# Swin attention on two 7x7 windows at a time: scores on 32x64 tiles, sums as columns of the value product, reciprocals once per strip by DMA

## The chip, the cores and the metric

The kernel runs on one Trainium2 chip with 8 cores. Each core computes 2 of the 16 images and no core waits for another. The metric is the device time of the slowest core in microseconds (us); lower is better.

## What is computed

A small vision tower: a patch embedding to a 56 x 56 grid of tokens with 64 channels, two Swin blocks, four linear-attention layers on 3137 tokens, and a mixture of experts. The change touches the attention of the two Swin blocks. Cut to that:

```
xw = window_partition(layernorm(x))             # 64 windows of 7x7 = 49 tokens per image
q, k, v = xw @ qkv_w.T + qkv_b                  # 8 heads of 8 channels
attn = softmax((q * 8**-0.5) @ k.T + rel_pos_bias + mask)    # 49 x 49 per head
x = x + proj(attn @ v)
x = x + ffn(layernorm(x))
```

The second block shifts the grid by 3 and masks across the image's edge. Everything is float32.

## The kernel before

All activations lie with 2 images x 64 channels on the 128 partitions and tokens along the columns. A Swin block has 8 strips of 8 windows; a strip is 392 columns (`STRIP`), a window 49 (`WIN`). The program is written out by hand for every engine: each has one loop over slots, each slot issues its operations in a fixed order, and semaphores (`sa["s"]`, `sa["add"]`, ...) hold an engine until its operand is there. Queues are strictly in order, so an operation behind a waiting one waits too. TensorE (PE) multiplies, ScalarE (ACT) evicts and takes exponentials, VectorE (DVE) adds bias and takes maxima, GpSimd (POOL) builds head blocks and subtracts, SyncE (SP) issues DMAs.

`swin_attention` (L623) handles one window of both images per slot `i`, 64 of them (`NG`) and 10 more to drain:

- Scores (L684): queries stand block-diagonally by image in `qbd`, so that one full-array product gives 128 rows (image, query). The moving operand `kbd` holds the window's keys once per head, cleared elsewhere by `headmask` (POOL, L874). A float32 product is issued as two passes, so every matmul counts twice in the profile. Scores alternate between PSUM banks 1 and 2.
- Softmax: DVE scales and adds the bias (L834) and takes the maximum per head (L838); POOL subtracts (L879); ACT writes the exponentials to `prob` (L767), heads 64 columns apart.
- Turning: four PE transposes (L692) per window into banks 3 and 4, evicted by ACT to `probT` (L780).
- Values: for four windows at a time PE makes values (L731), ACT stores them in `vb` (L790), even heads on the upper partitions, odd ones on the lower, and zeros elsewhere.
- Output: eight products per window on four 32-column tiles (L748) give the weighted values, and four products with a matrix of ones, `sums` (L753), give the softmax's sum beside each. Banks 6 and 7 take two windows each. DVE takes the reciprocals (L852) and multiplies (L857).
- Per strip: Q (L701), K (L705) and the projection (L723) share bank 0; POOL adds the projection to the residual stream (L886).

Behind the last strip the second layer norm (L228, L247, L268) and the feed-forward (L380, L389) follow. Ahead of the scores, POOL sets two rows of every normalised strip (L281, L283).

The functions that the diff touches:

## Time and profile before

| | |
|---|---|
| three timed runs | 911.84, 911.9 and 916.3 us, median 911.9 |
| span of the profiled execution (slowest core) | 912.4 us |
| spans of the eight cores | 905.4 to 912.4 us, mean granted clock 0.976 to 0.984 |
| busy: PE, ACT, DVE, POOL | 839.8, 595.1, 572.2, 386.7 us |
| the two attention stages, first scores to the end of the last projection | 54.5 to 201.0 and 241.7 to 387.2 us |

The profiled execution has no time of its own beside its span; it lies 0.5 us over the median of the timed runs. Lines such as L684 are lines of the kernel. "PEld" is the loading of weights, which overlaps PE. Busy times of single groups may overlap each other, since PE starts a product before the one before it has left the array; what a group costs on PE is better read from the chain of waits, which goes from start to start.

### The profile page before, as it was taken

How to read it: one execution, taken by the hardware profiler on the slowest of the kernel's cores; microseconds unless marked ns; L12 is line 12 of the kernel's file. 1: busy time of each engine (PE TensorE's matmuls, PEld its weight loads, DVE VectorE, ACT ScalarE, POOL GpSimd, SP SyncE). 2: the span in 40 equal slices, each digit the busy share in tenths (PEclk: the TensorE clock that was granted, in tenths of full speed). 3: DMA queues.
4: the chain of work that ended last, by engine and by line, in shares of the span. 5: the costliest groups of instructions: out<-in, count | busy, mean ns of one | idle time of the engine just before them, and what ended most of it. 6: DMA issues, size and time to landing. Idle time of an engine off the chain costs nothing.

```text
span 912.4 us, 19993 instructions; the slowest of 8 cores (905.4 to 912.4 us)
## 1 busy us (share of the span) xinstructions
PE 839.8 (92%) x7587; PEld 473.2 (52%) x7587; DVE 572.2 (63%) x1027; ACT 595.1 (65%) x1188; POOL 386.7 (42%) x464
## 2 busy tenths in 40 slices
PE   6989999999899999999899989989998997788994
PEld 3446666654466666545574476357447633433442
DVE  4458888883588888836675558167546837363332
ACT  1466766677766766686677677767766677455662
POOL 2077788840678788503060033006003400154663
PEclk9989999999999999999999999999999999799998
DMA  3160000000000000000100000000000000454871
GB/s 77 12 173 2 2 3 3 2 2 1 1 2 3 2 3 3 2 1 1 48 1 1 1 1 1 1 1 2 1 1 1 1 1 1 80 118 95 170 154 38
DMA packets 28179, 23.06 MB, mean 25 GB/s; under 512 B 18021, under 2 KB 26853, under 8 KB 27926
## 3 DMA queue, kind: packets, MB, share of 16 engines
q1 hardware_dynamic: 27694, 21.70, 10.8%
q8 instruction: 62, 1.02, 0.5%
q14 instruction: 31, 0.25, 0.1%
q10 hardware_dynamic: 392, 0.09, 0.0%
HBM read 19.82 MB, written 1.81 MB: 24 GB/s over the span
## 4 chain that ended last, share of the span: by engine, by line
PE 76%; DVE 8%; ACT 6%; issue 3%; POOL 3%; SPq 1%; DMA 1%; POOLq 0%; DVEq 0%; ACTq 0%
PE bank L684 10%; PE bank L228 8%; PE bank L389 8%; PE bank L380 7%; PE bank L692 5%; PE bank L748 4%; PE bank L1578 4%; PE bank L1587 4%; PE bank L1152 3%; PE bank L1066 2%; PE bank L731 2%; PE bank L753 2%; PE bank L1141 2%; PE bank L1163 2%; PE bank L1283 2%
## 5 line engine op out<-in xcount | busy, mean ns | idle before, releaser
L879 POOL TENSOR_TENSOR ssb<-ssb,smax 128x392 f32<-128x392 f32 x128 | 107.8, 842 | 56.1 <-DVE smax L838 56.1
L767 ACT ACTIVATE prob<-ssb 128x392 f32<-128x392 f32 x128 | 69.0, 539 | 93.9 <-POOL ssb L879 91.8
L684 PE MATMUL bank<-kbd,qbd 128*128 128x392 f32 x256 | 120.3, 555 | 3.0 <-issue 3.0
L874 POOL TENSOR_TENSOR kbd<-ksb,headmask 128x392 f32<-128x392 f32 x128 | 108.3, 847 | 0.9 <-ACT ksb L808 0.9
L247 ACT ACTIVATE rs<-bank,rows 128x396 f32<-128x396 f32 (+1 forms) x128 | 74.2, 591 | 49.6 <-PE bank L228 45.6
L228 PE MATMUL bank<-KS,spread 128*128 128x396 f32 (+1 forms) x240 | 97.4, 529 | 8.1 <-ACT KS L241 2.8
L1243 POOL TENSOR_TENSOR qs<-raw,qm 99x512 f32<-99x512 f32 x16 | 17.2, 1076 | 206.2 <-DVE qm L1213 206.2
L852 DVE RECIPROCAL rcp<-bank 128x196 f32<-128x196 f32 x64 | 88.3, 1379 | 17.5 <-PE bank L753 17.0
L1645 ACT ACTIVATE hid<-bank,mv 128x396 f32<-128x396 f32 x128 | 65.2, 592 | 34.4 <-PE bank L1578 34.4
L1666 DVE SCALAR_TENSOR_TENSOR pos<-bank,mv,KS 128x396 f32<-128x396 f32 x64 | 39.9, 629 | 71.9 <-PE bank L1587 62.1
L692 PEld LDWEIGHTS bank<-ident,prob 128*128 128x128 f32 x512 | 63.5, 141 | 40.9 <-issue 23.0
L380 PE MATMUL bank<-XN,w1p 64*128 64x396 f32 (+1 forms) x384 | 75.8, 520 | 5.8 <-ACT hid L409 3.5
L409 ACT ACTIVATE hid<-bank,lv 128x396 f32<-128x396 f32 x128 | 63.3, 610 | 21.8 <-PE bank L380 21.7
L692 PE MATMUL bank<-ident,prob 128*128 128x128 f32 x512 | 77.2, 273 | 0.0
L780 ACT ACTIVATE probT<-bank 128x512 f32<-128x512 f32 x128 | 74.3, 582 | 2.3 <-PE bank L692 1.5
L838 DVE TENSOR_REDUCE smax<-ssb 128x8 f32<-128x392 f32 x128 | 71.8, 561 | 4.4
L1680 POOL TENSOR_TENSOR pos<-pos 128x396 f32<-128x396 f32 x56 | 57.3, 1024 | 40.7 <-DVE pos L1666 36.1
L228 PEld LDWEIGHTS bank<-KS,spread 128*128 128x128 f32 x240 | 42.7, 196 | 57.3 <-ACT KS L241 16.6
L418 DVE SCALAR_TENSOR_TENSOR Y<-bank,lv,Y 128x396 f32<-128x396 f32 x32 | 20.2, 630 | 73.8 <-PE bank L389 73.8
L380 PEld LDWEIGHTS bank<-XN,w1p 64*128 64x128 f32 x384 | 33.0, 186 | 48.0 <-issue 20.4
L1587 PE MATMUL bank<-hid,mw 128*64 128x396 f32 x256 | 51.9, 526 | 4.9 <-DVE pos L1666 4.9
L1578 PE MATMUL bank<-XN,w1e 64*128 64x396 f32 x256 | 52.7, 531 | 0.0
(214 smaller groups left out, 1632.6 us busy)
## 6 DMA issues: line engine op xcount, KB each, us to landing
KS<-moe_weights SPq DMA_DIRECT2D x128, 99.0 KB, 3.5
lw<-in_lin_w SPq DMA_DIRECT2D x4, 512.0 KB, 10.4
pos<-in_positions SPq DMA_DIRECT2D x1, 1584.0 KB, 10.5
out<-raw SPq DMA_DIRECT2D x14, 99.0 KB
tw<-in_tok_w SPq DMA_DIRECT2D x2, 512.0 KB, 5.3
rel<-in_rpb_rev SPq DMA_DIRECT2D x49, 3.1 KB, 2.5
mw<-in_moe_w SPq DMA_DIRECT2D x1, 520.0 KB
w1f<-in_moe_w SPq DMA_DIRECT2D x1, 512.0 KB
```

The costliest lines, as they stand in the source:

```text
L228: pe.matmul(banks[var_banks[k % NV]][:, 0:width], spread[:, :], square_of(k), start=True, stop=True).then_inc(s_var, 1)
L247: act.activation(rs[:, (it * CH + k) % RS, 0:width], banks[var_banks[k % NV]][:, 0:width], ACT.Abs_reciprocal_sqrt, bias=eps).then_inc(s_r ...
L380: pe.matmul(up_bank(n + h)[:, 0:width], w1p[r, it, j * P:(j + 1) * P], XN[r, k * width:(k + 1) * width], start=True, stop=True).then_inc(s ...
L389: last = pe.matmul(banks[4 + k % 2][h * C:(h + 1) * C, 0:width], w2[:, j * C:(j + 1) * C], hid[:, 4 * (k % 3) + 2 * j + h, 0:width], start ...
L684: pe.matmul(banks[1 + i % 2][:, 0:HEADS * WIN], qbd[:, (i // NW) % 2, i % NW, :], kbd[:, i % 4, :, :], start=True, stop=True).then_inc(sa[ ...
L692: last = pe.transpose(banks[3 + g % 2][:, j * P:(j + 1) * P], prob[:, g % 3, 2 * j:2 * j + 2, :], ident[:, :])
L780: act.activation(probT[:, g % 2, :, :].rearrange("p a b -> p (a b)"), banks[3 + g % 2][:, :], ACT.Copy).then_inc(sa["tev"], 1)
L852: dve.reciprocal(rcp[:, q % 2, :], o[:, 4 * WIN:8 * WIN]).then_inc(sa["rcp"], 1)
L874: pool.tensor_tensor(kbd[:, g % 4, :, :], k.unsqueeze(1).broadcast_to([P, HEADS, WIN]), headmask[:, :].unsqueeze(2).broadcast_to([P, HEADS ...
L879: pool.tensor_tensor(ssb[:, i % 3, :, :], ssb[:, i % 3, :, :], smax[:, i % 3, :].unsqueeze(2).broadcast_to([P, HEADS, WIN]), ALU.subtract) ...
L1578: pe.matmul(banks[UP[i % 4]][:, 0:CW], w1e[r, e * P:(e + 1) * P], XN[r, k * CW:(k + 1) * CW], start=True, stop=True).then_inc(sm["up"], 1)
L1587: last = pe.matmul(banks[4 + m % 2][h * C:(h + 1) * C, 0:CW], mw[:, MW["w2"] + e * C:MW["w2"] + (e + 1) * C], hid[:, (2 * m + h) % 8, :], ...
```

## The change

Two neighbouring windows (a unit) are handled per slot: 32 units (`UNITS`) and 8 slots to drain.

- Scores: the 128 channels are cut into four groups of 32 (four heads of one image). Each group and each of the two windows is a product on a tile of 32 rows and 64 columns, 196 columns wide (four heads of 49 keys), with one PSUM bank per row group and one half of the partitions per window. Score rows are then (window, query), and the 16 heads of both images stand side by side. The queries need no block-diagonal form (`qsb`); `kbd` is half as wide per window.
- The scores of a unit fill banks 1 to 4, the turned weights banks 5 and 6, the output bank 7, and Q, K, values and the projection share bank 0. Each is there once, where the scores, the transposes and the output had two buffers.
- Exponentials are written in place into `ssb`, from which the transposes read; `prob` is gone.
- `vb` gets a constant column of ones per head, so the value product gives the sums as rows 16 and 17 of each group of 32. The `sums` products are gone.
- The unnormalised output goes to `oraw`. Once per strip, SP gathers the sums by four DMAs to 128 partitions, DVE takes one reciprocal of 49 columns, SP stores it to DRAM and spreads it by eight DMAs over the partitions of each head, and DVE multiplies the whole strip.

The order of a slot on PE changes too: scores, value product, values, transposes, then Q, K or the projection. The diff, cut to its core:

```diff
         ident = sb("ident", [P, P])
         bdmask = sb("bdmask", [P, P])
-        banks = [ctx.enter_context(nc.psum_tensor(f"bank{i}", [P, 512], F32)) for i in range(8)]
+        psum = ctx.enter_context(nc.psum_tensor("bank", [P, 8, 512], F32))
+        banks = [psum[:, i, :] for i in range(8)]
...
+UPS, UNITS = NW // 2, NW * NW // 2
+TWOQ, TPU = HEADS // 2, HEADS * WIN
 bias = sbt("bias", [P, 4, HEADS * WIN])
-qbd = sbt("qbd", [P, 2, NW, P])
+qsb = sbt("qsb", [P, 2, STRIP])
 ksb = sbt("ksb", [P, 2, STRIP])
-kbd = sbt("kbd", [P, 4, HEADS, WIN])
-probT = sbt("probT", [P, 2, 4, P])
-osb = sbt("osb", [P, 2, 2, STRIP])
-ssb = sbt("ssb", [P, 3, HEADS, WIN])
-smax = sbt("smax", [P, 3, HEADS])
-prob = sbt("prob", [P, 3, HEADS, C])
-vb = sbt("vb", [P, 8, 2, HEADS // 2, QUAD])
-rcp = sbt("rcp", [P, 2, 4 * WIN])
+kbd = sbt("kbd", [P, 4, TWOQ, 2 * WIN])
+ssb = sbt("ssb", [P, 3, 2 * HEADS, C])
+smax = sbt("smax", [P, 3, 2 * HEADS])
+probT = sbt("probT", [P, 2, 2 * TPU])
+vb = sbt("vb", [P, 2, 4, 2, HEADS // 2, QUAD])
+oraw = sbt("oraw", [P, 2, 2, STRIP])
+osb = sbt("osb", [P, 2, STRIP])
+totals = sbt("totals", [P, WIN])
+rcp = sbt("rcp", [P, WIN])
+rspread = sbt("rspread", [P, 2, STRIP])
+rd = nc.dram_tensor("swin_reciprocals", (HEADS, 2 * NW, WIN), F32, kind="Internal").ap()
...
-        for m in (qbd[:, :, :, :], prob[:, :, :, :], vb[:, :, :, :, :]):
-            pool.memset(m, 0.0).then_inc(s_tc, 1)
-        pool.wait_ge(s_tc, 3)
+        pool.memset(rspread[:, :, :], 1.0).then_inc(s_tc, 1)
+        pool.memset(ssb[:, :, :, :], 0.0).then_inc(s_tc, 1)
+        pool.memset(vb[:, :, :, :, :, :], 0.0).then_inc(s_vz, 1)
+        pool.wait_ge(s_vz, 1)
+        for e in range(2):
+            ones = vb[e * C:(e + 1) * C, :, :, :, :, 2 * HD + e].rearrange("p a w h j -> p (a w h j)")
+            pool.memset(ones, 1.0).then_inc(s_tc, 1)
+        pool.wait_ge(s_tc, 4)
...
-    SLOTS = NG + 10
+    SLOTS = UNITS + 8
+    score_banks = psum[:, 1:5, 0:TWOQ * WIN]
+    prob_banks = psum[:, 5:7, :].rearrange("p h (x n) -> p h x n", n=C)[:, :, :, 0:WIN]
+
+    def queries_at(i):
+        return i // UPS + 1 if i % UPS == 0 and i // UPS + 1 < NW else None
+
+    def keys_at(i):
+        return i // UPS + 1 if i % UPS == 1 and i // UPS + 1 < NW else None
+
+    def values_at(i):
+        return i // 2 if i % 2 == 0 and 0 <= i < UNITS else None
+
+    def projection_at(i):
+        s, r = divmod(i - 11, UPS)
+        return s if r == 0 and 0 <= s < NW else None
+
+    def values_bank_free(pe, i):
+
+        if i % UPS == 0 and i >= 12:
+            pe.wait_ge(sa["pev"], at("pev", NW, (i - 12) // UPS))
+        elif i % UPS == 2 and i // UPS + 1 < NW:
+            pe.wait_ge(sa["kev"], at("kev", NW, i // UPS + 1))
+        elif i:
+            pe.wait_ge(sa["vev"], at("vev", UNITS // 2, i // 2 - 1))
+        else:
+            pe.wait_ge(sa["kev"], at("kev", NW, 0))
...
-            if 0 <= i < NG:
+            if 0 <= i < UNITS:
                 if i == 0:
                     pe.wait_ge(s_xn, norms * CH + CH)
-                pe.wait_ge(sa["kbd"], at("kbd", NG, i))
-                if i % NW == 0:
-                    pe.wait_ge(sa["qev"], at("qev", NW, i // NW))
-                if i >= 2:
-                    pe.wait_ge(sa["add"], at("add", NG, i - 2))
-                pe.matmul(banks[1 + i % 2][:, 0:HEADS * WIN], qbd[:, (i // NW) % 2, i % NW, :],
-                          kbd[:, i % 4, :, :], start=True, stop=True).then_inc(sa["s"], 1)
-            g = i - 3
-            if 0 <= g < NG:
-                pe.wait_ge(sa["exp"], at("exp", NG, g))
-                if g >= 2:
-                    pe.wait_ge(sa["tev"], at("tev", NG, g - 2))
-                for j in range(4):
-                    last = pe.transpose(banks[3 + g % 2][:, j * P:(j + 1) * P],
-                                        prob[:, g % 3, 2 * j:2 * j + 2, :], ident[:, :])
+                pe.wait_ge(sa["kbd"], at("kbd", UNITS, i))
+                if i % UPS == 0:
+                    pe.wait_ge(sa["qev"], at("qev", NW, i // UPS))
+                if i >= 1:
+                    pe.wait_ge(sa["add"], at("add", UNITS, i - 1))
+                for w in range(2):
+                    a = (i % UPS * 2 + w) * WIN
+                    for g in range(4):
+                        r = slice(g * QUAD, (g + 1) * QUAD)
+                        last = pe.matmul(psum[w * C:w * C + WIN, 1 + g, 0:TWOQ * WIN],
+                                         qsb[r, (i // UPS) % 2, a:a + WIN],
+                                         kbd[r, i % 4, :, w * WIN:(w + 1) * WIN], start=True, stop=True)
+                last.then_inc(sa["s"], 1)
+            u = i - 3
+            if 0 <= u < UNITS:
+                pe.wait_ge(sa["tev"], at("tev", UNITS, u))
+                pe.wait_ge(sa["vev"], at("vev", UNITS // 2, u // 2))
+                if u == 0:
+                    pe.wait_ge(sa["pbev"], it + 1)
+                if u >= 1:
+                    pe.wait_ge(sa["oev"], at("oev", UNITS, u - 1))
+                for h in range(2):
+                    for w in range(2):
+                        for j in range(HEADS // 2):
+                            a = (h * 4 + j) * 2 * WIN + w * WIN
+                            o = (h * 2 + w) * WIN
+                            last = pe.matmul(banks[7][j * QUAD:(j + 1) * QUAD, o:o + WIN],
+                                             vb[:, u // 2 % 2, u % 2 * 2 + w, h, j, :],
+                                             probT[:, u % 2, a:a + WIN], start=True, stop=True)
+                last.then_inc(sa["av"], 1)
+            m = values_at(i)
+            if m is not None:
+                values_bank_free(pe, i)
+                for n in range(4):
+                    a = (4 * m + n) * WIN
+                    for e in range(2):
+                        last = pe.matmul(banks[0][e * C:(e + 1) * C, n * C:(n + 1) * C], XN[:, a:a + C],
+                                         tw[:, it, TW["v"] + e * C:TW["v"] + (e + 1) * C],
+                                         start=True, stop=True)
+                last.then_inc(sa["v"], 1)
+            u = i - 2
+            if 0 <= u < UNITS:
+                pe.wait_ge(sa["exp"], at("exp", UNITS, u))
+                if u >= 1:
+                    pe.wait_ge(sa["tev"], at("tev", UNITS, u - 1))
+                for h in range(2):
+                    for j in range(HEADS // 2):
+                        last = pe.transpose(banks[5 + h][:, j * P:(j + 1) * P],
+                                            ssb[:, u % 3, 2 * (4 * h + j):2 * (4 * h + j) + 2, :],
+                                            ident[:, :])
                 last.then_inc(sa["t"], 1)
...
+            s = queries_at(i)
+            if s is not None:
                 if s == 0:
                     pe.wait_ge(s_xn, norms * CH + 1)
-                if s >= 3:
-                    pe.wait_ge(sa["pev"], at("pev", NW, s - 3))
+                else:
+                    pe.wait_ge(sa["vev"], at("vev", UNITS // 2, i // 2))
                 pe.matmul(banks[0][:, 0:STRIP], tw[:, it, TW["q"]:TW["q"] + P],
                           XN[:, s * STRIP:(s + 1) * STRIP], start=True, stop=True).then_inc(sa["q"], 1)
...
+            s = projection_at(i)
+            if s is not None:
+                pe.wait_ge(sa["nrm"], at("nrm", NW, s))
+                if i - 1 < UNITS:
+                    pe.wait_ge(sa["vev"], at("vev", UNITS // 2, (i - 1) // 2))
                 else:
                     pe.wait_ge(sa["pev"], at("pev", NW, s - 1))
                 for h in range(2):
                     last = pe.matmul(banks[0][h * C:(h + 1) * C, 0:STRIP], tw[:, it, TW["p"]:TW["p"] + C],
-                                     osb[:, s % 2, h, :], start=True, stop=True)
+                                     osb[:, h, :], start=True, stop=True)
...
+                act.wait_ge(sa["sub"], at("sub", UNITS, u))
+                sv = ssb[:, u % 3, :, 0:WIN]
+                act.activation(sv, sv, ACT.Exp).then_inc(sa["exp"], 1)
...
+                act.activation(probT[:, u % 2, :].rearrange("p (h x n) -> p h x n", h=2, n=WIN),
+                               prob_banks, ACT.Copy).then_inc(sa["tev"], 1)
...
+                act.activation(qsb[:, s % 2, :], banks[0][:, 0:STRIP], ACT.Identity,
+                               bias=tv[:, it, TV["q"]:TV["q"] + 1]).then_inc(sa["qev"], 1)
...
+                    dve.wait_ge(sa["t"], at("t", UNITS, i - 3))
...
+                sv = ssb[:, i % 3, :, 0:WIN]
+                dve.scalar_tensor_tensor(
+                    sv.rearrange("p (h g n) m -> p h g n m", h=2, g=2),
+                    score_banks.rearrange("p (h g) (n m) -> p h g n m", h=2, n=TWOQ), QSCALE,
+                    window.rearrange("p (g n m) -> p g n m", g=2, n=TWOQ).unsqueeze(1)
+                    .broadcast_to([P, 2, 2, TWOQ, WIN]), ALU.mult, ALU.add).then_inc(sa["add"], 1)
+                dve.wait_ge(sa["add"], at("add", UNITS, i))
+                dve.tensor_reduce(smax[:, i % 3, :], sv,
...
+            u = i - 3
+            if 0 <= u < UNITS:
+                dve.wait_ge(sa["av"], at("av", UNITS, u))
+                c = u % UPS * 2 * WIN
+                dve.tensor_copy(oraw[:, u // UPS % 2, :, c:c + 2 * WIN],
+                                banks[7][:, 0:4 * WIN].rearrange("p (h n) -> p h n", h=2))\
+                    .then_inc(sa["oev"], 1)
+            s, r = divmod(i - 7, UPS)
+            if r == 0 and 0 <= s < NW:
+                dve.wait_ge(sa["gather"], at("gather", NW, s) * 4 * 16)
+                dve.reciprocal(rcp[:, :], totals[:, :]).then_inc(sa["rcp"], 1)
...
+            s, r = divmod(i - 10, UPS)
+            if r == 0 and 0 <= s < NW:
+                dve.wait_ge(sa["spread"], at("spread", NW, s) * 8 * 16)
+                if s:
+                    dve.wait_ge(sa["pj"], at("pj", NW, s - 1))
+                dve.tensor_tensor(osb[:, :, :], oraw[:, s % 2, :, :], rspread[:, :, :], ALU.mult)\
                     .then_inc(sa["nrm"], 1)
...
+            u = i + 2
+            if 0 <= u < UNITS:
+                if u % UPS == 0:
+                    pool.wait_ge(sa["kev"], at("kev", NW, u // UPS))
+                if u >= 4:
+                    pool.wait_ge(sa["s"], at("s", UNITS, u - 4))
+                c = u % UPS * 2 * WIN
+                k = ksb[:, (u // UPS) % 2, c:c + 2 * WIN]
+                pool.tensor_tensor(kbd[:, u % 4, :, :], k.unsqueeze(1).broadcast_to([P, TWOQ, 2 * WIN]),
+                                   headmask[:, :].unsqueeze(2).broadcast_to([P, TWOQ, 2 * WIN]), ALU.mult)\
                     .then_inc(sa["kbd"], 1)
-            if 0 <= i < NG:
-                pool.wait_ge(sa["max"], at("max", NG, i))
-                pool.tensor_tensor(ssb[:, i % 3, :, :], ssb[:, i % 3, :, :],
-                                   smax[:, i % 3, :].unsqueeze(2).broadcast_to([P, HEADS, WIN]),
+            if 0 <= i < UNITS:
+                pool.wait_ge(sa["max"], at("max", UNITS, i))
+                sv = ssb[:, i % 3, :, 0:WIN]
+                pool.tensor_tensor(sv, sv, smax[:, i % 3, :].unsqueeze(2).broadcast_to([P, 2 * HEADS, WIN]),
                                    ALU.subtract).then_inc(sa["sub"], 1)
...
+    @block.sync
+    def _(sp):
+        for s in range(NW):
+            sp.wait_ge(sa["oev"], at("oev", UNITS, UPS * (s + 1) - 1))
+            for j in range(HEADS // 2):
+                sp.dma_start(totals[QUAD * j:QUAD * (j + 1), :],
+                             oraw[QUAD * j + 2 * HD:QUAD * j + 2 * HD + 2, s % 2, :, :])\
+                    .then_inc(sa["gather"], 16)
+            sp.wait_ge(sa["rcp"], at("rcp", NW, s))
+            sp.dma_start(rd[:, :, :].rearrange("h w n -> (h w) n"), rcp[:, :]).then_inc(sa["rout"], 16)
+            sp.wait_ge(sa["rout"], 16 * at("rout", NW, s))
+            for h in range(HEADS):
+                a = QUAD * (h // 2) + HD * (h % 2)
+                row = rd[h:h + 1, :, :].rearrange("h w n -> h (w n)")
+                sp.dma_start(rspread[a:a + HD, :, :].rearrange("p h n -> p (h n)"),
+                             row.broadcast_to([HD, 2 * STRIP])).then_inc(sa["spread"], 16)
```

## Rows read from the trace of the kernel before

**Rows 1.** Busy time by stretch, each engine's with its count, then granted clock.

```profile
54.50:57.50 3.00, 2.98 (x5) 1.74 (x6) 1.19 (x3) 0.23 (x1) 1.57 (x3) 0.50 0.80 249
...
89.50:107.00 17.50, 17.50 (x282) 10.82 (x281) 15.21 (x25) 11.79 (x24) 13.93 (x18) 1.00 0.01 3
```

**Rows 2.** Chain of waits, a steady strip, in order of time: start, duration, what.

```profile
101.75 0.86 PE bank L684 x2
102.60 0.44 PE bank L692 x4
...
103.85 0.31 PE bank L748 x16
104.16 0.17 PE bank L753 x8
...
109.16 0.66 PE bank L701 x2
109.82 0.62 PE bank L731 x16
```

**Rows 3.** Chain of waits at the ends of the two attention stages.

```profile
54.52 2.95 PE bank L684 x4
...
183.32 0.07 issue
...
200.15 0.83 PE bank L723 x4
...
241.72 2.95 PE bank L684 x4
...
386.34 0.83 PE bank L723 x4
```

**Rows 4.** Chain of waits in the first feed-forward.

```profile
219.78 2.94 PE bank L380 x16
```

**Rows 5.** Groups by line: busy us, mean ns of one, then idle before.

```profile
L874 POOL TENSOR_TENSOR kbd<-ksb,headmask 128x392 f32<-128x392 f32 x128 | 108.3, 847 | 0.9 <-ACT ksb L808 0.9
L879 POOL TENSOR_TENSOR ssb<-ssb,smax 128x392 f32<-128x392 f32 x128 | 107.8, 842 | 56.1 <-DVE smax L838 56.1
L852 DVE RECIPROCAL rcp<-bank 128x196 f32<-128x196 f32 x64 | 88.3, 1379 | 17.5 <-PE bank L753 17.0
L780 ACT ACTIVATE probT<-bank 128x512 f32<-128x512 f32 x128 | 74.3, 582 | 2.3 <-PE bank L692 1.5
...
L767 ACT ACTIVATE prob<-ssb 128x392 f32<-128x392 f32 x128 | 69.0, 539 | 93.9 <-POOL ssb L879 91.8
...
L834 DVE SCALAR_TENSOR_TENSOR ssb<-bank,rel 128x392 f32<-128x392 f32 x64 | 35.6, 557 | 12.9 <-PE bank L684 12.8
...
L790 ACT ACTIVATE vb<-bank 64x256 f32<-64x256 f32 x64 | 23.8, 372 | 1.4 <-PE bank L731 1.0
L857 DVE TENSOR_TENSOR osb<-bank,rcp 128x196 f32<-128x196 f32 x64 | 23.2, 362 | 2.2
...
L886 POOL TENSOR_TENSOR X<-X,psb 128x392 f32<-128x392 f32 (+3 forms) x32 | 18.8, 607 | 15.7 <-ACT psb L817 15.7
...
L817 ACT ACTIVATE psb<-bank,pbias 128x392 f32<-128x392 f32 x16 | 9.3, 583 | 3.0 <-PE bank L723 3.0
```

**Rows 6.** DMA issues: size of each, median us from issue to landing.

```profile
KS<-moe_weights SPq DMA_DIRECT2D x128, 99.0 KB, 3.5
...
rel<-in_rpb_rev SPq DMA_DIRECT2D x49, 3.1 KB, 2.5
...
moe_weights<-wT SPq DMA_DIRECT2D x32, 6.2 KB, 1.5
```

**Rows 7.** Timeline of SP's queue, in the mixture of experts.

```profile
779.71 5.41 SPq L1510 DMA_DIRECT2D moe_weights<-wT  x12
```

**Rows 8.** Timeline of POOL ahead of the first block, with idle before.

```profile
45.02 0.41 POOL L281 MEMSET XN<- 1x392 f32 x1 [34.71 <-DVE XN L266]
```

More of the change, by code:

```diff
@@ L757, in _ @@
+                        if i in (UNITS + 2, UNITS + 3):
+                            pe.wait_ge(sa["add"], at("add", UNITS, UNITS - 1))
+                            for k in LN2_DVE[2 * (i - UNITS - 2):2 * (i - UNITS - 1)]:
+                                pe.wait_ge(s_sqd, squares_before["dve"] + k + 1)
+                                pe.matmul(banks[LN2_BANKS[k]][:, 0:STRIP], spread[:, :], strip_square(k),
+                                          start=True, stop=True).then_inc(s_var, 1)
                 @block.scalar
@@ L794, in _ @@
+                        s = queries_at(i)
+                        if s is not None:
                             act.wait_ge(sa["q"], at("q", NW, s))
                             if s >= 2:
[L796 to L802 removed]
@@ L812, in _ @@
+                        if s is not None:
                             act.wait_ge(sa["pj"], at("pj", NW, s))
```

190 lines of the change are left out of this document (50 added, 140 removed).

## The prediction

> **What bounds the kernel now.** I read the page first: TensorE (PE) is busy for 839.8 of the 912.4 us. That is an average over stages, so I then took the stretches of the stage that changes. In one steady strip of eight windows (17.5 us) PE is busy in every slice at the full granted clock, while VectorE (DVE) has 15.2, GpSimd (POOL) 13.9 and ScalarE (ACT) 11.8 us of work [rows 1]. The chain of waits says the same more sharply: through the steady strips it never leaves PE, and a window costs 0.85 for scores, 0.44 for four transposes, 0.31 for sixteen value passes and 0.17 for eight sum passes, 1.77 us; per strip come two values groups of 0.62, Q and K of 0.66 each and a projection of 0.81 [rows 2]. Eight times 1.77 plus 3.4 is the 17.5. The ends of each block, from the first scores to the end of the last projection, are the reader's yardstick: 54.52 to 200.98 and 241.72 to 387.17, 146.5 and 145.5 us, together 291.9 [rows 3]. Only these two stretches change; the other 620 us keep their code.
>
> **The change, part by part.** A unit is two windows; a strip has four units, a block 32.
>
> *Scores.* Two full-array products of 392 columns per window become eight 32-row by 64-column tiles of 196 columns per unit, in two passes each, so sixteen instructions. No row shows such a tile. The nearest: four column tiles run fully abreast in the sums, eight passes of 98 columns in 0.17 us, 21 ns each [rows 2]; for 196 columns that is 42 ns, times sixteen 0.68. If all eight tiles run abreast it is half, 0.34. Two row tiles abreast are shown in the feed-forward: sixteen passes of 392 columns in 2.94, 184 ns each, so 92 for 196 and 1.47 for sixteen [rows 4]. I take 0.51, midway between the first two, because four row groups and two column groups are each of a kind that the trace shows abreast.
>
> *Change of tile shape.* Scores of two 392-column passes cost 0.85 after 32-column work, but Q, the same size behind the transposes (same shape), 0.66: a change of shape costs 0.19 [rows 2]. Scores keep one, so 0.70 in all (0.53 to 1.66 by the bounds above). The transposes no longer follow the scores directly but 32- or 64-column work, so eight of them cost 2 x 0.44 + 0.19 = 1.07. Sixteen more value passes behind the same entry add 0.20 (the sums' streaming rate for 49 columns, 10 ns, and a little for issue), so 32 cost 0.51. The Trainium skill, page TensorEngine Tiling (Array Packing), section Tiling Modes, says that changing the mode, not just the tile, drains TensorE, which speaks against this order; the 0.85 against 0.66 agrees. Without that rule and row the sum below would be 0.38 x 31 x 2 = 24 us lower, about 851.
>
> *PE per strip.* Unit: 0.70 + 0.51 + 0.31 (half a values group) + 1.07 = 2.59. Four units 10.4, plus Q, K and projection 2.13: 12.5 us, against 17.5. The sum passes (0.34 per unit) are gone, and the scores shrink by 1.0 per unit, which is most of the gain.
>
> *The other engines per strip.* DVE: from 196 to 392 columns a tensor operation goes from 362 to 557 ns, 1 ns a column, so the 784-wide add costs 0.95, the max, a pass over the same columns, as much, and the 196-wide copy costs 0.36; the reciprocal of 196 columns took 1.379, of 49 columns I take 0.46 (a quarter is 0.34); the strip's multiply 0.95 [rows 5]. 4 x 2.26 + 0.46 + 0.95 = 10.5. The 64 long reciprocals, 88.3 us, vanish, but they ran beside PE. POOL: the key blocks halve to one 0.85 per unit, the subtract doubles to at most 1.68, and the residual is 1.2 per strip: 11.3. ACT: 256 to 512 columns go from 372 to 582 ns, 0.82 ns a column, so exp 0.86, copy of the turned weights 0.81, values 0.37 per unit, and three strip evictions of 0.58: 9.9 [rows 5]. PE's 12.5 stays longest, but now only just.
>
> *Single buffers.* Scores have all four of their banks once, so do the transposes, the value product has one bank, and Q, K, values and projection share bank 0. In the slot of a Q, PE must wait until ACT has emptied the values. So, from one subtract to the one two slots later: exp 0.86, values 0.74, Q 0.66, scores 0.70, add 0.95, max 0.95, subtract 1.68, 6.5 us and six hand-offs of 0.02 to 0.07 (the longer in [rows 3]), 6.8. PE's own work in those two slots is 6.5. That is 0.3 lost; another 0.3 for hand-offs in the other two slots gives 13.1 per strip. Nothing lost would be 12.5; I keep 14 as the upper end, one more 0.9.
>
> *Sums by DMA.* Per strip SyncE (SP) issues four gathers, one store of the reciprocals and eight spreads, 0.45 us apart [rows 7], 5.9 us of a queue that had nothing to do here. Landing of small transfers, from issue: 1.5 (6 KB to DRAM in 396 B pieces), 2.5 (28 B pieces), 3.5 (99 KB broadcasts, many at a time) [rows 6]. I take 2.0, with 1.5 and 3.5 as ends. Gather: 3 x 0.45 + 2.0 = 3.35. DVE asks for it one slot (3.27) after its last copy, and add, max and copy of the next unit lie between, so it stalls for 0.1. The reciprocal, the store and the spread take 0.46 + 2.0 + 5.15 = 7.6; DVE asks three slots (9.8) later: hidden. If that cover goes, DVE's add, hence PE's next scores, are queued behind. Queries take one copy of 392 columns instead of two half-partition ones, off the path. The larger clearing of buffers lies on POOL, which sits idle for 34.7 us before the first LN row memset [rows 8].
>
> *Ends of a block.* 31 slots of 3.27 lie between the first and the last scores: 101.5. Then everything is in series: scores 0.70, add 0.95, max 0.95, subtract 1.68, exp 0.86, transposes 1.07, copy 0.81, product 0.51, copy 0.36, gather 3.35, reciprocal 0.46, store 2.0, spread 5.15, multiply 0.95, projection 1.62: 21.4, with hand-offs 22. The projection stands at twice its 0.81, because PE has by then been waiting for some 12 us. In the kernel before, the first scores ran at a granted clock of 0.50 (1.2 GHz) [rows 1], after PE's work had thinned to single products with gaps, and the first rows lost 1.25 + 0.65 + 0.44 = 2.3 us [rows 2, 3]. I charge 2.3 at the start, as before, and 1.5 to the products behind the projection. Block: 101.5 + 22 + 2.3 + 1.5 = 127.3.
>
> *Sum.* 912.4 - (291.9 - 2 x 127.3) = 875 us. The profiled execution's 912.4 is the span of its slowest core; the median of the runs is 911.9, half a microsecond less, and I make no difference.
>
> **The rivals.** (a) Everything overlaps: scores at 0.53, no waits, landing 1.5. PE 11.8 per strip, over POOL's 11.3: (13.1 - 11.8) x 7.75 x 2 = 20, and 3 us less in the tails: 852. For it: the column tiles already run four abreast. Against: single buffers everywhere. (b) Slower: row tiles run only two abreast, scores 1.66. Then PE has 16.3 per strip and no other wait shows: (16.3 - 13.1) x 7.75 x 2 = 50, so 925. For it: the only row tiles in the trace are pairs at 184 ns. Against: those use 128 columns, where two is all there is. It decides from scores of about 1.4 us per unit on. (c) The DMA round trip shows: landing 3.5. The gather stalls DVE by 1.6, the spread (10.6 against 9.8) by 0.8, so seven strips lose 2.3 more each and the tail 4.5: 41 in both blocks, 916. The point is about 3.4 us. For it: the median of the broadcasts. Against: those move 99 KB among others, and the queues are empty here. (d) The waits are worse than thought, 14 to 14.8 per strip: 890 to 902. (e) The change doesn't shorten PE at all: excluded as a whole, since the sum passes are certainly gone, but (b) holds what is left of it.
>
> **How the numbers follow.** Forecast 0.52 (own range 860 to 890, from 12.5 or 14 per strip and landing up to 2.5), (a) 0.14, (d) 0.16, (b) 0.08, (c) 0.06, and 0.04 for losses that happen to cancel. Leaving (b), (c) and the last out, 848 to 907 holds 0.82. About 0.5% is what a measurement of this kernel tells from no change: faster 0.82, same 0.05, slower 0.13.
>
> **What would show it.** Right: PE's chain per unit near 2.6 us with scores near 0.70 and transposes near 1.07; slots of about 3.3 us; DVE's wait at the strip's reciprocal under 0.5 us on average; some 22 us from the last scores to the last projection, with PE idle in it for about 12 us and a granted clock near 0.5 at its end. Wrong: scores of 1.4 or more per unit; the chain running over DVE's reciprocal and multiply in each strip; POOL's subtract above 1.7 us so that POOL sets the strip; or a clock that falls inside the steady strips, because PE's gaps have grown.

## The result and the profile after

The changed kernel takes 878.9 us (median of three runs, 878.25 to 879.35), the kernel before 911.9 in the same job (911.84 to 916.3); the ratio of the runs is 0.9621, 95% interval 0.959 to 0.9652. Some runs fall into a slower state of the chip, here one of each kernel at 893.57 and 936.5 us, and such runs are left out of all times in this document. Four more jobs with the kernel before gave it 912.7 to 913.2, so the runs below are compared by their ratios to the kernel before of the same job. The forecast was 875 (848 to 907). Spans by core are 868.1 to 876.9 us, and the profiled core is the slowest, 876.9.

The stretches come first, as before: a strip with its window row (start and end, its length, then busy us and count of PE, PEld, DVE, ACT and POOL, the granted clock, the DMA share and GB/s). The second stretch is one steady strip, from one first scores to the next.

```profile
86.24:97.30 11.06, 9.18 (x208) 6.08 (x207) 9.20 (x12) 7.89 (x13) 9.36 (x8) 1.00 0.07 15
97.30:111.03 13.73, 11.85 (x266) 7.83 (x265) 11.15 (x14) 9.72 (x15) 10.91 (x10) 1.00 0.09 21
```

A strip takes 13.73 us where [rows 1] had 17.50, and no engine fills it any more: PE has 11.85 of it, DVE 11.15, POOL 10.91. So something makes them wait for each other. The chain of waits through this stretch (start, duration, what) tells what:

```profile
87.94 0.97 DVE smax L875
88.91 0.10 DVE oraw L885
...
89.10 2.24 DVE osb L901
91.34 0.90 DVE ssb L869
...
92.26 0.98 DVE smax L875
...
93.31 1.53 POOL ssb L923
...
96.44 0.93 PE bank L771 x2
97.37 0.51 PE bank L723 x16
97.88 0.49 PE bank L740 x32
98.36 1.02 PE bank L761 x8
...
100.05 0.60 PE bank L723 x16
```

Compare it with [rows 2], where it never left PE. PE's own steps came near their prices or below them: scores 0.51 to 0.60 (0.70 forecast), value product 0.49 (0.51), eight transposes 1.02 (1.07). But now the chain runs over DVE's strip multiply (L901), which takes 2.24 us for 784 columns, while add and maximum of the same width take 0.97. The timeline of DVE and POOL at that place (start, duration, engine, instruction, and idle before it) shows why:

```profile
88.99 1.52 POOL L923 TENSOR_TENSOR ssb<-ssb,smax 128x784 f32<-128x784 f32 x1 [0.35 <-DVE smax L875]
89.10 2.24 DVE L901 TENSOR_TENSOR osb<-oraw,rspread 128x784 f32<-128x784 f32 x1
...
90.46 1.57 POOL L917 TENSOR_TENSOR kbd<-ksb,headmask 128x392 f32<-128x392 f32 x1
...
91.26 0.96 DVE L869 SCALAR_TENSOR_TENSOR ssb<-bank,rel 128x784 f32<-128x784 f32 x1
```

The multiply starts 0.11 us after POOL's subtract and ends 0.83 after the subtract's end. POOL's key product behind the subtract takes 1.57 where 0.84 is usual, and ends 0.7 after the multiply. As it looks, one of the two engines stands still while the other works. The length of the multiply elsewhere fits this: it takes 2.24 where 1.41 us of the subtract are left at its start, 1.49 at 274.35, where 0.66 are left (it waited 0.66 for its spread there), and 0.97 where nothing runs on POOL, so it is each time what is left plus its own 0.97, less 0.14. The scores for L869 were finished at about 89.5; their add waits until 91.26 behind the multiply. Over both blocks the groups by line are these (busy us, mean ns, then idle before):

```profile
L923 POOL TENSOR_TENSOR ssb<-ssb,smax 128x784 f32<-128x784 f32 x64 | 97.3, 1520 | 50.6 <-DVE smax L875 50.5
...
L917 POOL TENSOR_TENSOR kbd<-ksb,headmask 128x392 f32<-128x392 f32 x64 | 61.0, 956 | 0.6 <-POOL XN L283 0.6
...
L901 DVE TENSOR_TENSOR osb<-oraw,rspread 128x784 f32<-128x784 f32 x16 | 30.0, 1878 | 17.5 <-DMA rspread<-swin_reciprocals 17.5
...
L891 DVE RECIPROCAL rcp<-totals 128x49 f32<-128x49 f32 x16 | 7.3, 458 | 7.2 <-DMA totals<-oraw 7.2
```

The shortest L901, in a tail where POOL idles, takes 0.975; the mean of 1.878 hides two kinds. DVE waits for the spread five times, 17.5 us in all, nearly all of it at the ends; the exception is 0.66 in one strip of the second block.

The blocks lie at 54.50 to 183.22 and 226.07 to 352.43, 128.7 and 126.4 us, where [rows 3] had 146.5 and 145.5. 36.8 us are saved there, and 1.3 lost elsewhere: the span fell by 35.5. The tail of the first block, here from its last scores to the end of its last projection, takes 26.4 us (24.6 in the second). Its part from the last strip's sums on, in the chain:

```profile
168.20 0.66 SPq L936
...
170.25 1.95 DMA totals<-oraw
...
172.22 0.48 DVE rcp L891
...
172.72 2.79 DMA swin_reciprocals<-rcp
...
178.62 1.95 DMA rspread<-swin_reciprocals
...
180.59 0.99 DVE osb L901
...
181.62 1.60 PE bank L786 x4
...
184.46 5.58 PE bank L228 x8
```

PE has nothing to do from 173.2 to 181.6 but for this round trip, and then comes back at half its clock, as the windows show (0.50 is 1.2 GHz):

```profile
173.00:177.00 4.00, 0.22 (x1) 0.00 (x0) 0.00 (x0) 0.53 (x1) 0.39 (x1) 0.96 0.09 20
177.00:181.00 4.00, 0.00 (x0) 0.00 (x0) 0.41 (x1) 0.00 (x0) 0.00 (x0) 0.50 0.21 41
...
185.00:189.00 4.00, 4.00 (x7) 2.03 (x6) 3.08 (x6) 2.58 (x6) 0.00 (x0) 0.50 0.00 0
```

### The profile page after: what moved, and what is told of

It reads as the page before. It is cut to its first block, busy times and chain, and to the rows that moved or that the text cites. A ratio compares the mean times of both kernels' runs of the same rounds, so it can differ in the third digit from the quotient of the medians.

```text
span 876.9 us, 18822 instructions; the slowest of 8 cores (868.1 to 876.9 us)
## 1 busy us (share of the span) xinstructions
PE 759.3 (87%) x7331; PEld 429.6 (49%) x7331; DVE 505.6 (58%) x867; ACT 561.3 (64%) x1044; POOL 335.3 (38%) x338
## 4 chain that ended last, share of the span: by engine, by line
PE 58%; DVE 14%; ACT 8%; issue 6%; POOL 6%; SPq 3%; DMA 3%; POOLq 0%; ACTq 0%; DVEq 0%
PE bank L228 8%; PE bank L389 8%; PE bank L380 7%; PE bank L1638 4%; PE bank L1647 3%; PE bank L1212 3%; POOL ssb L923 3%; DVE ssb L869 3%; DVE osb L901 3%; PE bank L1126 2%; PE bank L1223 2%; PE bank L1201 2%; PE bank L761 2%; PE bank L1343 2%; DVE smax L875 2%
## 5 line engine op out<-in xcount | busy, mean ns | idle before, releaser
L923 POOL TENSOR_TENSOR ssb<-ssb,smax 128x784 f32<-128x784 f32 x64 | 97.3, 1520 | 50.6 <-DVE smax L875 50.5
L247 ACT ACTIVATE rs<-bank,rows 128x396 f32<-128x396 f32 (+1 forms) x128 | 74.6, 589 | 55.1 <-PE bank L228 51.1
L228 PE MATMUL bank<-KS,spread 128*128 128x396 f32 (+1 forms) x240 | 102.6, 554 | 8.1 <-ACT KS L241 2.8
L806 ACT ACTIVATE ssb<-ssb 128x784 f32<-128x784 f32 x64 | 56.0, 876 | 43.3 <-POOL ssb L923 42.8
L1740 POOL TENSOR_TENSOR pos<-pos 128x396 f32<-128x396 f32 x56 | 57.4, 1025 | 37.7 <-DVE pos L1726 32.8
L761 PE MATMUL bank<-ident,ssb 128*128 128x128 f32 x512 | 70.2, 280 | 0.0
L875 DVE TENSOR_REDUCE smax<-ssb 128x16 f32<-128x784 f32 x64 | 62.1, 970 | 2.2
L825 ACT ACTIVATE probT<-bank 128x784 f32<-128x784 f32 x64 | 52.6, 822 | 14.9 <-PE bank L761 14.0
L917 POOL TENSOR_TENSOR kbd<-ksb,headmask 128x392 f32<-128x392 f32 x64 | 61.0, 956 | 0.6 <-POOL XN L283 0.6
L740 PE MATMUL bank<-probT,vb 128*32 128x49 f32 x2048 | 36.4, 212 | 28.0 <-ACT probT L825 22.0
L761 PEld LDWEIGHTS bank<-ident,ssb 128*128 128x128 f32 x512 | 55.0, 141 | 4.3
L740 PEld LDWEIGHTS bank<-probT,vb 128*32 128x32 f32 x2048 | 27.9, 111 | 49.9 <-ACT probT L825 39.6
```

Source lines behind the costliest of these rows:

```text
L228: pe.matmul(banks[var_banks[k % NV]][:, 0:width], spread[:, :], square_of(k), start=True, stop=True).then_inc(s_var, 1)
L247: act.activation(rs[:, (it * CH + k) % RS, 0:width], banks[var_banks[k % NV]][:, 0:width], ACT.Abs_reciprocal_sqrt, bias=eps).then_inc(s_r ...
L740: last = pe.matmul(banks[7][j * QUAD:(j + 1) * QUAD, o:o + WIN], vb[:, u // 2 % 2, u % 2 * 2 + w, h, j, :], probT[:, u % 2, a:a + WIN], st ...
L761: last = pe.transpose(banks[5 + h][:, j * P:(j + 1) * P], ssb[:, u % 3, 2 * (4 * h + j):2 * (4 * h + j) + 2, :], ident[:, :])
L875: dve.tensor_reduce(smax[:, i % 3, :], sv, op=ALU.max, axis=AX.X).then_inc(sa["max"], 1)
L923: pool.tensor_tensor(sv, sv, smax[:, i % 3, :].unsqueeze(2).broadcast_to([P, 2 * HEADS, WIN]), ALU.subtract).then_inc(sa["sub"], 1)
```

## The experiments

The question was why a strip takes 13.7 us when PE needs under 12, and what the ends cost. All kernels are the changed one with the edit shown; index ranges, and waits that only follow from the edit, are cut from the code.

**The multiply as a copy.**

```diff
-dve.tensor_tensor(osb, oraw[:, s % 2], rspread, ALU.mult)
+dve.tensor_copy(osb, oraw[:, s % 2])
```

> Leaves out the division: the strip's multiply on VectorE becomes a copy of the same 784 columns, at the same place and behind the same waits, with one operand from SBUF instead of two; the output is not normalised. Theory M (the multiply, 2.24 us beside a working GpSimd and 0.97 where GpSimd is idle, holds the next add and with it the strip): the copy takes 0.9 us or less, GpSimd's key block beside it falls from 1.57 to 0.84, the strip from 13.7 to about 12.3, the whole from 878 to 855 to 863. Theory P (the strip is PE's own work of about 11.7 us and its waits on other things, and the multiply fits into slack): within 3 us of 878.

872.2 us, ratio 0.9556 (0.9541 to 0.957). The copy's shortest, median and longest time in ns:

```profile
L901 DVE COPY osb<-oraw x16: 568/1832/1835, 93.2 to 346.3; 128x784 f32<-128x784 f32 x16
```

It takes 0.57 in a tail but 1.83 in the strips; the strip fell from 13.73 to 13.32, by just the 0.41 that the operation became shorter. So it lies on the chain one for one, but the time lies between the two theories, since a one-input copy is held beside POOL as well.

**The multiply on POOL.**

```diff
-dve.tensor_tensor(osb, oraw[:, s % 2], rspread, ALU.mult)
+pool.tensor_tensor(osb, oraw[:, s % 2], rspread, ALU.mult)
```

> Moves the strip's multiply from VectorE to GpSimd, behind the subtract of the same slot; the same result. Theory M: VectorE loses 2.24 us per strip and GpSimd gains about 1.5, of which it has 3 to spare, so the strip falls by 1 or more and the whole to 857 to 868. Theory P: no change, within 3 us of 878. A third, that GpSimd is as tight as the others: slower than 878.

875.8 us, 0.9594 (0.958 to 0.9609), not the 857 to 868 of theory M; its interval overlaps that of the changed kernel. There it takes 1.85, strip 13.5. DVE is free of it, but POOL has 1.85 more, and DVE's copies now wait for POOL (9.3 us over both blocks): with two buffers of `oraw` the edit has to make a strip's first copy wait until the multiply two strips before has been done.

**No transfers.** Gather, reciprocal, store and spreads go; `rspread` keeps ones.

```diff
-dve.wait_ge(sa["gather"], at("gather", NW, s) * 4 * 16)
-dve.reciprocal(rcp[:, :], totals[:, :]).then_inc(sa["rcp"], 1)
...
-dve.wait_ge(sa["spread"], at("spread", NW, s) * 8 * 16)
...
-@block.sync
-def _(sp):
...
```

> Leaves out the sums by DMA: no gather, no reciprocal, no store and no spread, and no wait on them; the multiply stays, by a constant 1, so the output is not normalised. If the round trip is hidden in the steady strips and only the ends of the blocks show it (as predicted), the strip keeps its 13.7 us within 0.4 and the two tails lose the 10 to 13 us each that lie between the last copy and the last multiply: 850 to 858. If the round trip also paces the strips (theory D), the strip falls below 13 and the whole below 845.

857.4 us, 0.9392 (0.9371 to 0.9414). From the first to the last scores both blocks take 102.3 and 101.8 us, as with the transfers; the tails fall from 26.4 and 24.6 to 18.9 and 16.2, less than the 10 to 13 us each that were expected. So in the strips the round trip is hidden, and it is paid at the ends; the other 6 of the 21 us lie outside the blocks, 2.4 of them right behind the first. The multiply takes 2.24 in the strips here too, so it isn't the transfers that hold it.

**The value products twice.**

```diff
-for h in range(2):
+for h in (0, 1, 0, 1):
```

> Adds work: every value product is made twice into the same bank, 32 more passes on PE per unit, some 0.40 us, on no other engine. If PE sets every slot (theory P): 64 x 0.40 = 26 us slower than 878, 900 to 906. If PE has slack where the chain runs over VectorE and GpSimd (theory M; some 2 us of a strip's 13.7): 10 to 20 us slower, 888 to 898.

887.5 us, 0.9725 (0.9709 to 0.9741). The 32 more passes raise L740 from 0.49 to 0.84, 22 us in 64 units; the run lost 9.5 (0.0104 of 913), a little less than theory M had, the stretch from first to last scores 4 us in each block. PE has slack in the strip: it isn't the only bound.

**Another form of the multiply.**

```diff
-dve.tensor_tensor(osb, oraw[:, s % 2], rspread, ALU.mult)
+dve.scalar_tensor_tensor(osb, oraw[:, s % 2], 1.0, rspread, ALU.mult, ALU.mult)
```

> The strip's multiply as scalar_tensor_tensor (times 1.0, times the spread reciprocals) in place of tensor_tensor, same operands, place and waits, same result. Theory L (in the changed kernel a tensor_tensor or copy whose operands are all in SBUF doesn't run beside a GpSimd instruction: it waits for the one that is running and holds the next; the form with a scalar, which reads the same operands, may not): the multiply takes about 1.0 in the steady strips, GpSimd's key block beside it 0.84, the strip 12.5 and the whole 860 to 867. Theory O (two SBUF operands beside a working GpSimd are slow whatever the form): 2.2 again, and within 3 us of 878.

879.2 us, 0.9636 (0.9619 to 0.9652). The multiply is at 2.24 again, strip 13.73. The form makes no difference, though L869, of the same form, takes 0.96 beside POOL. That one has an input in PSUM.

**Values ahead of the exponential.** The same kernel, and ACT empties the values' bank before it takes the exponential, so that Q can start sooner.

```diff
-act.wait_ge(sa["sub"], at("sub", UNITS, u))
-act.activation(sv, sv, ACT.Exp).then_inc(sa["exp"], 1)
 m = values_at(i)
...
 last.then_inc(sa["vev"], 1)
+act.wait_ge(sa["sub"], at("sub", UNITS, u))
+act.activation(sv, sv, ACT.Exp).then_inc(sa["exp"], 1)
```

> The same, and ScalarE evicts the values ahead of the exponential of the same slot, so that the Q product doesn't wait for subtract and exponential first. Theory Q (the chain subtract, exponential, values, Q, scores sets the slot of a Q): that slot, 4.69 us in the changed kernel, loses another 0.7 to 0.9 per strip, 10 to 12 us in all on top of the form with the scalar. If the chain only moves to the late exponential and the transposes behind it: within 3 us of the run without it.

877.5 us, 0.9611 (0.9595 to 0.9627). The slot with Q went from 4.69 to 3.68, but the others grew and the strip fell by 0.37 only: the exponential comes later, and the transposes behind it. In the strips ahead of the first multiply four slots even grew, from 12.12 to 12.75.

**Products in the tail's wait.** Twelve products that nobody reads, ahead of the last projection.

```diff
+if i == UNITS + 6:
+    for n in range(12):
+        pe.matmul(banks[5][:, 0:STRIP], spread, strip_square(0), ...)
```

> Only adds work: twelve idle products of 392 columns on PE at the end of each block, while PE waits for the last spread; nothing reads them. If what stands behind the wait is slow because the granted clock has fallen to 0.50: the last projection takes 0.8 instead of 1.6 and the eight second-norm products behind it 3 to 4 instead of 5.6, 2 to 4 us less per block, 871 to 875. If it is the chain over ScalarE that sets this part: within 2 us of 878, or slower by what the products overrun.

875.3 us, 0.9598 (0.9579 to 0.9617). The windows and chain of its trace:

```profile
177.00:181.00 4.00, 4.00 (x13) 2.28 (x12) 0.00 (x0) 0.53 (x1) 0.00 (x0) 1.00 0.21 50
```

```profile
177.30 7.90 PE bank L791 x24
185.20 0.83 PE bank L786 x4
...
187.27 2.21 PE bank L228 x6
...
189.51 0.94 PE bank L228 x2
```

The projection takes 0.83 for 1.60, the second norm's products 3.2 for 5.6. What stands behind the wait is paid at the lower clock, and that is at least 2 us a block: the twelve products outlast the wait (the multiply was done at 182.55, the projection began at 185.13), so the first tail itself is no shorter, 26.8 us.

**Spreads on two queues.** Four of the last strip's eight spreads are issued by ACT.

```diff
-for h in range(HEADS):
+for h in range(HEADS // 2 if s == NW - 1 else HEADS):
...
+act.wait_ge(sa["rout"], 16 * at("rout", NW, NW - 1))
+for h in range(HEADS // 2, HEADS):
...
+    act.dma_start(rspread[a:a + HD, :, :].rearrange("p h n -> p (h n)"),
+                  row.broadcast_to([HD, 2 * STRIP])).then_inc(sa["spread"], 16)
```

> Moves four of the eight spreads of the last strip of each block from SyncE's queue to ScalarE's, which is idle there. If the tail is the serial chain of issues and landings: four issues of 0.46 less in each tail, 3 to 4 us in all, 874 to 875. If the landing of the DMAs themselves grows when they start together, or ScalarE's queue is slower: within 1.5 us of 878.

876.7 us, 0.9605 (0.9591 to 0.9619). From the first spread's issue to the last landing it took 3.5 us at the end of both blocks, where it had been 5.0 and 5.1: the issues, not the landing (1.95 before, 2.14 now), could be halved. The run gained 2.2 us where 3 to 4 were expected, and the intervals overlap. The whole tails, 24.6 and 22.6 for 26.4 and 24.6, prove less, as the run with the other form of the multiply has 25.0 and 23.9 with all spreads on one queue.

**A reduction at the multiply's place.** So far: two inputs in SBUF are held in either form, a copy too. The maxima (L875) read SBUF only and aren't. Which is the rule?

```diff
-dve.tensor_tensor(osb, oraw[:, s % 2], rspread, ALU.mult)
+dve.tensor_reduce(osb, oraw[:, s % 2].unsqueeze(2), op=ALU.max, axis=AX.X)
```

> The strip's multiply becomes a maximum over groups of one element of the value products: the same 784 columns on VectorE, the same place, but one input in SBUF in place of two, and an operation that runs at one column per cycle (the output is left unnormalised). Theory 'second reader': what stands in GpSimd's way, and it in VectorE's, is a VectorE instruction that reads SBUF twice at a time (two inputs, or the copy that took 0.58 us alone for 784 columns); a reduction is none, as the maxima of the same size took 0.970 us with GpSimd's subtract beside them. Then it takes 0.97 us and not 2.24, the mask product behind the subtract 0.84 and not 1.57, the strip about 13.73 - 1.27 = 12.5 us, and with 12 such strips the run about 879 - 15 = 864 us (862 to 868). Rival 'the place': whatever runs on VectorE at that point on these buffers is held (by the transfers that read the value products, or by GpSimd whatever the form); then it takes 1.8 to 2.24 us again and the run 872 to 880 us.

866.3 us, 0.9488 (0.9454 to 0.9522). All sixteen take the same, and so does the key product. A source view, minimum, median and maximum in ns, and the groups:

```profile
L901 DVE TENSOR_REDUCE osb<-oraw x16: 956/959/970, 94.9 to 337.2; 128x784 f32<-128x784 f32 x16
```

```profile
L918 POOL TENSOR_TENSOR kbd<-ksb,headmask 128x392 f32<-128x392 f32 x64 | 53.8, 843 | 0.6 <-POOL XN L283 0.6
```

The strip is 12.45 us, as expected, with PE at 11.63 of it. So what holds the multiply isn't its place, nor `oraw`, `osb` or SBUF as such. It depends on the operation: those with two inputs in SBUF are held in either form, and the copy is. That the copy, too, uses a second access to SBUF is argued (it passes 784 columns in 0.57 us alone, the reduction in 0.96), not shown by a run. The chain of this run then shows what is next: the reciprocal's wait for the sums, which the slow multiply had covered.

```profile
97.05 1.93 DMA totals<-oraw
...
99.00 0.04 DVE rcp L891
...
99.39 0.93 DVE ssb L869
```

DVE waits 1.00 us there in a strip, 19.5 over both blocks (7.2 in the changed kernel).

**The multiply in another slot.** Nothing left out.

```diff
-s, r = divmod(i - 10, UPS)            # multiply in slot 4 * s + 10; projection 4 * s + 11
+s = normalise_at(i)                   # 4 * s + 12; projection: 4 * s + 14 (strips 0 to 5)
+oraw = sbt("oraw", [P, 3, 2, STRIP])
```

> The multiply of strips 0 to 5 of a block moves two slots later, to VectorE's longest gap (1.94 us, ahead of the scores behind the Q product, 95.97 to 97.98 in the trace after the change), the projection three slots later; a third buffer for the value products. Nothing is left out. Theory 'second reader': there the running GpSimd instruction is the mask product (95.73 to 96.57), so the multiply waits at most 0.6 us, ends before the next scores and holds no add; the subtract behind it is held up to 1.0 us, which its exponential (needed a slot later) can bear. Strip 12.4 to 13.0 us, 10 to 12 strips: 864 to 871 us. Rival 'the order of the slot': the Q slot is the longest already and the chain through subtract, exponential and transposes takes the microsecond back as when ScalarE's eviction was moved; strip 13.4 to 13.8, 875 to 881 us.

880.9 us, ratio 0.9645 (0.961 to 0.9679): nothing gained. The multiply is held as before, as the timeline says:

```profile
93.98 0.47 DVE L895 RECIPROCAL rcp<-totals 128x49 f32<-128x49 f32 x1 [1.28 <-DMA totals<-oraw]
...
95.31 0.97 DVE L877 TENSOR_REDUCE smax<-ssb 128x16 f32<-128x784 f32 x1
...
96.36 1.52 POOL L927 TENSOR_TENSOR ssb<-ssb,smax 128x784 f32<-128x784 f32 x1 [1.53 <-DVE smax L877]
96.46 2.25 DVE L905 TENSOR_TENSOR osb<-oraw,rspread 128x784 f32<-128x784 f32 x1
```

Behind a maximum a multiply always meets the subtract which that maximum has let go, in this slot as in the old one. And with the multiply gone from its place the reciprocal waits 1.28 for the sums. The edit did a second thing: the projection went from a slot without values to one with them. Q, K, values and projection share bank 0, so it now waits until ACT has emptied the values, 6.5 us over ten strips, where in the changed kernel it waits for no values at all. What that costs shows in the last run.

**The same with both edits of the tail.** Ten products, spreads on two queues.

> The moved multiply together with ten products in the wait of the tail and half of the last strip's spreads on ScalarE's queue. If the three edits add up, it lies the 3 to 4 us and 1.5 to 2 us that these gave alone below the run with the moved multiply: 4.5 to 6 us, that is 858 to 866 us if the move brings what 'second reader' says, 869 to 876 if it brings nothing. If the products only hide what the spreads shorten, 3 to 4 us.

876.1 us, 0.958 (0.9545 to 0.9614), in the same job 4.8 us below the run before by the times and 5.9 by the ratios: about the sum of what the two edits of the tail gave alone (3.6 and 2.2).

**The multiply ahead of the maximum.** On top of the last kernel's edits.

```diff
 dve.scalar_tensor_tensor(sv, score_banks, QSCALE, window, ...)   # add
+normalise(dve, i)
 dve.tensor_reduce(smax, sv, op=ALU.max, axis=AX.X)
...
-s, r = divmod(i - 7, UPS)             # reciprocal
+s = {4 * s + (8 if s < NW - 2 else 7): s for s in range(NW)}.get(i)
```

> As the last kernel (products in the tail's wait, spreads on two queues, multiply two slots later, projection three), but the multiply stands ahead of the slot's maximum in place of behind it, where the maximum before it had just let GpSimd's subtract go, and the reciprocal one slot later, where the sums have landed. Nothing is left out. Theory 'second reader': ahead of the maximum GpSimd has at most the end of a mask product to finish, so the multiply takes 0.97 to 1.6 us and not 2.25, the next add is not held, and the strip comes near the 12.4 us of the run whose multiply was a reduction; with 10 to 12 strips that is 8 to 15 us below the 876 us of the last kernel: 861 to 868 us. Rival 'the order of the slot': the subtract comes a microsecond later wherever the multiply stands, and the strip stays at 13.3 us or more: 872 to 877 us.

870.5 us, 0.9532 (0.9509 to 0.9555), the fastest kernel with the full computation, though between the ranges of both theories.

```profile
105.76 1.52 POOL L942 TENSOR_TENSOR ssb<-ssb,smax 128x784 f32<-128x784 f32 x1 [0.19 <-DVE smax L897]
105.86 0.97 DVE L890 SCALAR_TENSOR_TENSOR ssb<-bank,rel 128x784 f32<-128x784 f32 x1
...
106.74 1.36 DVE L693 TENSOR_TENSOR osb<-oraw,rspread 128x784 f32<-128x784 f32 x1
...
107.23 1.57 POOL L936 TENSOR_TENSOR kbd<-ksb,headmask 128x392 f32<-128x392 f32 x1
...
108.03 0.96 DVE L897 TENSOR_REDUCE smax<-ssb 128x16 f32<-128x784 f32 x1
...
109.74 0.58 PE L734 MATMUL bank<-kbd,qsb 32*49 32x196 f32 x16
...
110.43 0.98 DVE L890 SCALAR_TENSOR_TENSOR ssb<-bank,rel 128x784 f32<-128x784 f32 x1 [0.80 <-PE bank L734]
...
114.82 0.74 ACT L831 ACTIVATE vb<-bank 64x256 f32<-64x256 f32 x2
...
115.71 0.88 PE L797 MATMUL bank<-osb,tw 128*64 128x392 f32 x4 [0.58 <-ACT vb L831]
...
116.52 0.58 PE L734 MATMUL bank<-kbd,qsb 32*49 32x196 f32 x16
```

The multiply takes 1.36 and not 2.25, since only the last 0.54 of the subtract is left when it starts. But the strip is 13.51, hardly below the 13.57 of the two kernels before it, and the multiply is no longer what sets it: the next add (110.43) waits 0.80 for scores, not for DVE. The strip is now two rounds of one chain: scores, add, maximum, subtract, exponential, values, then a product in the values' bank, then the next scores. One round ends with Q (from the scores at 103.01 to those at 109.74, 6.73 us), the other with the projection in its new place (to 116.52, 6.78). In the changed kernel the projection's slot has no values, and no such second round exists. So the rival had the length of the strip right, for another reason than it gave: in the last three runs the projection's move takes back what the multiply's move may bring. That moving the multiply is worth nothing by itself isn't shown, as no run moved it and kept the projection clear of the values.

Of the 0.0048 or 4.4 us to the kernel before it, the two blocks account for 0.9 (250.7 for 251.6) and the intervals of the ratios overlap. In the two profiles the rest lies ahead of the first scores (55.1 for 57.4) and behind the second block (522.0 for 524.5), in code that the edit doesn't touch, so it can't be put down to it. Not tried: the projection one slot later, this order together with values ahead of the exponential, and a multiply with one input in PSUM.

## Why the prediction came near, and where it failed

*Size.* 875 was forecast and 879 came. Part of that is luck, as errors of both signs met. From first to last scores a block was to take 103.8 (101.5 and 2.3 for the start) and took 102.35 and 101.8; the tail was to take 22 and took 26.4 and 24.6. The forecast's 127.3 per block also holds 1.5 that lie behind the projection, where the measured 128.7 and 126.4 end; without them 251.6 were forecast for both blocks and 255.1 came, and what is neither a block nor right behind one came out 2.8 us shorter than before.

*Scores and shapes.* Forecast 0.70, measured 0.51 to 0.60, below the 0.68 of four abreast, so more than four tiles run abreast and rival (b) is out. Eight abreast with the surcharge of 0.19 for the change of shape would be 0.53, so the scores don't tell whether they pay it. The transposes at 1.02 do pay for one: twice [rows 2]'s 0.44 is 0.88. The Trainium skill's rule that a change of mode drains TensorE (page TensorEngine Tiling (Array Packing), section Tiling Modes) fits the transposes; the scores leave it open. Value product 0.49 (0.51). PE has 11.85 per strip, not 12.5.

*The step that failed* is the term "the strip's multiply 0.95", and with it the 0.6 us of waits per strip. It was scaled by columns from L857 and L834 in [rows 5], both with one input in PSUM (`osb<-bank,rcp`). The new one has both in SBUF and stands next to POOL's subtract: 2.24, and 0.73 more on the key product. Waits came to 1.9 per strip. The chain over the multiply in each strip was named as a sign of being wrong, and it is there. The run with the reduction shows the price: 12.45 a strip, and even that with 1.00 of waiting for sums. It also shows that the forecast gather stall of 0.1 held only under the cover of the long multiply; in the changed kernel itself the first reciprocal of each block, ahead of any multiply, waits 1.50 and 1.41.

*Single buffers* came as worked out: the chain from one subtract to the one two slots later, forecast at 6.8, takes 6.73 where no multiply lies in it (93.31 to 100.04). With the multiply holding the add the two slots around Q take 8.42 (88.88 to 97.30, scores to scores).

*The steady strip* is thus 13.73 for 13.1. The 31 slots still came to 102.35 and 101.8 for 101.5, because the first multiply comes only in the eleventh slot, and the 2.3 for the start hardly shows (the first slot takes 4.46 and 3.67, the same slot a strip later 3.89): from 58.96 to 71.44 and from there to 83.56 four slots take 12.5 and 12.1 us, from there on (97.30, 111.03) 13.7.

*POOL and ACT* came as worked out: subtract 1.52 (at most 1.68), exponential 0.876 (0.86), copy of the turned weights 0.822 (0.81).

*Transfers.* Hidden in the strips but for one wait of 0.66 and those of each block's first reciprocal, as forecast in the main; rival (c) is out by the run without them. The sizes were off: gathers 0.68 apart, not 0.45; landing 1.95 as taken; the store 2.8 to 3.3 us in the first block and 1.5 in the second (2.0); store to spreads landed 5.1 (5.15).

*Tails.* 26.4 and 24.6 for 22. From the last scores to the gather it took 11.35 and 10.7, where the terms sum to 7.9: the last add waits for a multiply, PE's last products run at the lower clock (the value product 0.93), and in the first block the gather stands 0.4 behind the spreads of the strip before on SP's queue. The gather's issues add 0.7.

*Clock.* The projection came at 1.60 (1.62), though PE had been idle for some 8.4 us and not 12. Between it and the feed-forward 2.4 and 1.7 us were added (1.5 forecast); the run with products in the wait gave all of that back (5.17 us in both blocks, as in the kernel before).

## What to carry to other kernels

Before a row is taken as the price of an operation, compare where its operands lie and what the neighbouring engine does at that moment, not just the number of columns. When several engines come within a tenth of each other, the sum of the longest one is no forecast of a strip; look for the operation that joins two chains, and ask before it is moved what it had been hiding and whose slot the operations behind it will fall into. The serial round trip by DMA cost nearly nothing inside the pipeline here, and at each end 7.5 and 8.4 of its some 12 us, with PE's return at the lower clock on top.

## What the runs showed of the hardware

A VectorE operation of 784 float32 columns with both inputs in SBUF took 0.97 us alone and 2.24 behind a GpSimd subtract just started; a copy 0.57 and 1.83; a reduction 0.96 in both cases, an add with one input in PSUM 0.96. A GpSimd product that came behind such a VectorE operation took 1.57 for 0.84, and 1.17 behind the copy. With 1.41, 0.66 and 0.54 us of the GpSimd instruction left, the two-input operation took 2.24, 1.49 and 1.36.

The Trainium skill, page SBUF — State Buffer, section Who interferes with whom, states such a rule: a VectorE instruction with two SBUF inputs contends with a GpSimd instruction that reads SBUF; a copy can enter a two-port mode, and then whichever of the two engines issues first blocks the other for its whole instruction; a `tensor_reduce` never contends on trn2. The numbers agree with it within 0.15 us: each held operation took what was left of the other engine's plus its own time alone, less 0.14 or 0.15. By that rule, and the prediction's own 1.68 and 0.95, L901 would have been estimated at up to 2.63 us ahead of time.

Sixteen passes on eight tiles of 32 rows and 64 columns, 196 columns wide, went by in 0.51 to 0.60 us at the full granted clock.
